# Two stages of a transformer and state-space kernel: other heads on GpSimd, other states turned on TensorE, and smaller pieces at the start of a batch

**Profiler page.** How to read it: one execution, slowest core, us unless ns; L and a number is a source line. 1 busy time by engine, 2 the same in 40 slices (tenths; PEclk the granted TensorE clock), 3 DMA queues, 4 the chain that set the end, 5 groups by cost and what they waited for, 6 DMA issues and landing times. The chain is left out here.

```text
span 6918.5 us, 125391 instructions
## 1 busy us (share of the span) xinstructions
PE 5697.9 (82%) x40354; PEld 3722.8 (54%) x40354; DVE 4890.5 (71%) x6194; ACT 4500.0 (65%) x7106; POOL 3751.5 (54%) x2047
## 2 busy tenths in 40 slices
PE   3688888878888888787733799899899988999999
PEld 3456666555656566565523344444444444666665
DVE  1788888888888888888877688888888884212221
ACT  1788888888888888888811678787878773111111
POOL 2677767767777677676522458566765763000000
PEclk7899999999999999999966899999999999999999
DMA  1212021121211112120022323223322233111110
GB/s 34 40 25 45 22 42 27 24 42 26 42 27 34 31 27 40 25 42 16 11 87 94 110 92 107 105 96 108 105 102 94 98 112 111 31 44 31 40 36 9
DMA packets 374622, 386.46 MB, mean 56 GB/s; under 512 B 223392, under 2 KB 300960, under 8 KB 374064
## 3 DMA queue, kind: packets, MB, share of 16 engines
q1 hardware_dynamic: 374064, 379.00, 19.0%
HBM read 293.58 MB, written 85.33 MB: 55 GB/s over the span
## 5 line engine op out<-in xcount | busy, mean ns | idle before, releaser
L326 DVE CUSTOM_DVE_ANT_0 srow<-srow,ps_s,cur 128x1024 f32<-128x1024 f32 x1024 | 1304.6, 1274 | 317.6 <-PE ps_s L469 272.5
L398 ACT ACTIVATE srow<-srow,nmax 128x1024 f32<-128x1024 f32 x1024 | 1186.1, 1158 | 285.2 <-DVE nmax L326 270.5
L407 ACT COPY AT<-ps_t 128x512 f32<-128x512 f32 x2048 | 1109.2, 593 | 244.6 <-PE ps_t L480 242.8
L480 PE MATMUL ps_t<-ident,srow 128*128 128x128 f32 x8192 | 1135.9, 284 | 17.6 <-ACT AT L407 16.3
L480 PEld LDWEIGHTS ps_t<-ident,srow 128*128 128x128 f32 x8192 | 999.6, 146 | 278.1 <-ACT AT L407 68.2
L469 PE MATMUL ps_s<-K,Q 96*128 96x512 bf16 x2048 | 644.8, 397 | 604.0 <-DVE nmax L326 517.7
L1518 POOL TENSOR_TENSOR c_hc<-c_hs,c_cs 128x1024 f32<-128x1024 f32 x384 | 922.7, 2421 | 365.6 <-PE c_ps_y L1471 217.5
L1471 PE MATMUL c_ps_y<-c_hc,c_ident 128*128 128x512 f32 x2048 | 1010.3, 622 | 63.3 <-POOL c_hc L1518 62.5
L1782 DVE TENSOR_TENSOR_SCAN c_hs<-c_da,c_pd 128x1024 f32<-128x1024 f32 x384 | 868.3, 2279 | 150.2 <-PE c_pd L1457 127.8
L315 DVE SCALAR_TENSOR_TENSOR srow<-ps_p,rho,R 128x1024 f32<-128x1024 f32 x640 | 817.9, 1278 | 0.6 <-ACT ps_p L361 0.6
L227 POOL TENSOR_TENSOR srow<-srow,R 128x1024 f32<-128x1024 f32 x256 | 643.4, 2513 | 47.0 <-POOL srow L225 47.0
(11 more groups left out here) (201 smaller groups left out, 8944.4 us busy)
## 6 DMA issues: line engine op xcount, KB each, us to landing
c_cs<-bc_rows_d SPq DMA_DIRECT2D x256, 512.0 KB, 3.8
c_bs<-bc_rows_d SPq DMA_DIRECT2D x64, 512.0 KB, 4.8
parts_d<-parts SPq DMA_DIRECT2D x65, 384.0 KB, 3.3
K<-parts_d SPq DMA_DIRECT2D x192, 128.0 KB, 4.5
Q<-parts_d SPq DMA_DIRECT2D x384, 64.0 KB, 2.9
ym_d<-c_conv SPq DMA_DIRECT2D x32, 512.0 KB, 2.8
d_ym<-ym_d SPq DMA_DIRECT2D x16, 1024.0 KB, 7.2
xt<-in_x SPq DMA_DIRECT2D x65, 128.0 KB, 3.2
```

The costliest lines, as they stand in the source:

```text
L326: nc.vector.tensor_tensor_reduce(r[:], r[:], ps_s[:], cur[k][:, h:h + 1], BIG, ALU.add, ALU.min, nmax[:, h % NROW:h % NROW + 1]).then_inc( ...
L398: nc.scalar.activation(r[:], r[:], ACT.Exp, scale=-1.0, bias=nmax[:, h % NROW:h % NROW + 1]).then_inc(e_ok, 1)
L407: nc.scalar.copy(AT[h % NAT][:, HG * half:HG * half + HG, :], ps_t[:, half]).then_inc(at_ok, 1)
L480: last = nc.tensor.transpose(ps_t[:, half, i, :], rows_sb[h % NROW][:, j * P:(j + 1) * P], ident[:])
```

**Timings so far.**

| what | value |
|---|---|
| median of 3 runs | 6917.88 us (6911.78 to 6922.61) |
| profiled execution | 6920.26 us, span 6918.5 us |
| PE busy | 5697.9 us (82%) |
| DVE busy | 4890.5 us (71%) |
| ACT busy | 4500.0 us (65%) |
| POOL busy | 3751.5 us (54%) |
| granted TensorE clock, mean | 0.922 |

**Task.**

```python
# attention, 16 heads of 16 columns
attn_scores = jnp.einsum('bihd,bjhd->bhij', q, k) / scale
logits = li[:, :, None, :] + lj[:, None, :, :] + rel_b        # three relations
relation_probs = jax.nn.softmax(logits, axis=-1)
bias = jnp.einsum('bijk,hk->bhij', relation_probs, logical_bias)
attn_scores = attn_scores + gate * bias
out = jnp.einsum('bhij,bjhd->bihd', jax.nn.softmax(attn_scores, axis=-1), v)
...
# mixer, 512 channels, 16 states
dt = jax.nn.softplus(jnp.einsum('blr,dr->bld', dt, dt_proj_w) + dt_proj_b)
dA = jnp.exp(dt[..., None] * A)
dBx = dt[..., None] * Bc[:, :, None, :] * xc[..., None]
def step(h, inp):
    dA_t, dBx_t, C_t = inp
    h = dA_t * h + dBx_t
    return (h, jnp.einsum('bdn,bn->bd', h, C_t))
h0 = jnp.zeros((B, D_INNER, D_STATE), dtype=x.dtype)
_, ys = jax.lax.scan(step, h0, ...)
y = jnp.swapaxes(ys, 0, 1) + Dp * xc
y = y * silu(z)
```

**Modification.** In attention the heads whose factor GpSimd forms are 1, 4, 8, 12 instead of 4, 8, 12, 15; head 1 is formed in the tile before. VectorE now reads one operand of every factor from the PSUM copy `ps_p` (before, heads 0 and 1 read it from SBUF), so the copy comes one head earlier. The copy of the row `cur` goes from VectorE to ScalarE and is made two tiles ahead. Some small steps of GpSimd, ScalarE and TensorE move by a head. In the mixer 10 states instead of 12 are turned, in groups of 2, 3, 3 and 2; of states 4, 8 and 12 GpSimd does the product with C for the second chunk. For state 0 of the first pair a matmul with a row of ones spreads B into PSUM and VectorE multiplies from there (`times_b`), with GpSimd doing the product with C. The step sizes of a batch are made in halves, the ScalarE table is asked for earlier, and the end of the batch before is put in another order.

```diff
-    POOL_HEADS = (4, 8, 12, 15)
+    POOL_HEADS = (1, 4, 8, 12)
...
-    FROM_PSUM = 2
...
-                wait(dve, kap_ok, t + 1)
-                wait(dve, a12_ok, t + 1)
+                wait(dve, cur_ok, t + 1)
                 wait(dve, p_ok, 2 * t)
-                wait(dve, s_ok, H * (t - 1))
-                nc.vector.tensor_scalar(cur[k][:].unsqueeze(1), small[:, bass.ds(t % (2 * NT), 1), :],
-                                        1.0, None, ALU.mult).then_inc(cur_ok, 1)
-                dve.wait_ge(cur_ok, t + 1)
...
             if h == 0:
-                wait(dve, p_ok, 2 * t + 2)
-            elif h == FROM_PSUM:
                 wait(dve, pc_ok, t + 1)
-            p1 = R[k][1] if h < FROM_PSUM else ps_p
             wait(dve, t_ok, 2 * (H * t + h) + 2)
-            nc.vector.scalar_tensor_tensor(r[:], p1[:], rho[:, h:h + 1], R[k][0][:],
+            nc.vector.scalar_tensor_tensor(r[:], ps_p[:], rho[:, h:h + 1], R[k][0][:],
...
+        def act_cur(act, t, k):
+            wait(act, kap_ok, t + 1)
+            wait(act, a12_ok, t + 1)
+            nc.scalar.copy(cur[k][:].unsqueeze(1), small[:, bass.ds(t % (2 * NT), 1), :]).then_inc(cur_ok, 1)
...
+                pool_f(pool, 0, 0, 1)
...
-                if followed(t, pro):
-                    pool_rem(pool, t - 1 + AHEAD)
...
-                    pool_lo(pool, t - 1 + AHEAD)
+                    pool_rem(pool, t - 1 + AHEAD)
...
+                if followed(t, pro):
+                    pool_lo(pool, t - 1 + AHEAD)
...
-                pool_f(pool, t, k, 15)
+                if look:
+                    pool_f(pool, t + 1, 1 - k, 1)
...
-                    elif look:
-                        dve_f(dve, t + 1, 1 - k, 0)
...
+                    if look and u == 15:
+                        dve_f(dve, t + 1, 1 - k, 0)
...
+                for t in range(2):
+                    act_cur(act, t, t)
...
-                    if look and u in (1, 4, 5):
-                        act_rel(act, t + 1, 1 - k, (1, 4, 5).index(u))
-                    if followed(t, pro) and u == 3:
+                    if look and u in (1, 3, 4):
+                        act_rel(act, t + 1, 1 - k, (1, 3, 4).index(u))
+                    if followed(t, pro) and u == 4:
...
-                    if look and u == 9:
+                    if look and u == 8:
                         act_y0(act, t + 1)
-                    if pro and u == 11:
+                    if pro and u == 12:
                         act_d(act, t + AHEAD)
-                    if look and u == 15:
+                    if look and u == 14:
                         act_p(act, t + 1, 1 - k)
+                    if u == 15 and not (isinstance(t, int) and t >= TILES - 2):
+                        act_cur(act, t + 2, k)
...
-                    if pro and u == 10:
+                    if pro and u == 11:
                         pe_g(pe)
-                    if pro and u in (12, 13):
-                        pe_qk_proj(pe, p, om_next, u - 12)
+                    if pro and u in (13, 14):
+                        pe_qk_proj(pe, p, om_next, u - 13)
...
-        ROWS_N = (0, 1, 6, 11)
+        ROWS_N = (0, 1, 4, 8, 12, 15)
         ROWS_T = tuple(n for n in range(NS) if n not in ROWS_N)
...
+        def by_vector(pair, n):
+            return pair == 0 and n == 0
+
+        def by_pool(pair, n, c):
+            return n in ROWS_T or by_vector(pair, n) or c == 1 and n in (4, 8, 12)
+
+        UNITS = [(pair, n, c) for pair in range(PAIRS) for n in range(NS) for c in range(2)]
+        T_UNITS = [u for u in UNITS if u[1] in ROWS_T]
+        B_UNITS = [u for u in UNITS if u[1] in ROWS_N]
+        P_UNITS = [u for u in B_UNITS if not by_vector(*u[:2])]
+        A_UNITS = [u for u in UNITS if u[1] in ROWS_T or by_vector(*u[:2])]
+        HP_UNITS = [u for u in UNITS if by_pool(*u)]
+        HD_UNITS = [u for u in UNITS if not by_pool(*u)]
+        T_ROWS = [(pair, n) for pair in range(PAIRS) for n in ROWS_T]
+        B_ROWS = [(pair, n) for pair in range(PAIRS) for n in ROWS_N if not by_vector(pair, n)]
...
+            def first_row(b):
+                pe.wait_ge(xa_free, NH * CH * b + NH * CH)
+                for n in range(NH):
+                    last = nc.tensor.matmul(bank(n), row0[:], bc[0:NS, n * HALF:(n + 1) * HALF], start=True, stop=True)
+                last.then_inc(b0_ok, 1)
...
-                turn_b(b)
+                first_row(b)
                 project_dt(b, 1)
                 project_z(b, 0)
                 project_z(b, 1)
+                turn_b(b)
...
                 project_dt(b, 2)
+                turn_db(b, 0, 2, 0)
                 project_dt(b, 3)
...
             with pool.Fori(0, B) as b:
-                for i in range(2):
-                    for c in range(2):
-                        times_b(b, 0, i, c)
                 for pair in range(PAIRS):
-                    for n in ROWS_T:
+                    for n in range(NS):
                         for c in range(2):
-                            times_c(b, pair, n, c)
-                            if n + 3 in ROWS_N:
-                                times_b(b, pair, ROWS_N.index(n + 3), c)
-                            if pair == 0 and n >= NS - 2:
-                                times_b(b, 1, n - NS + 2, c)
+                            if n in ROWS_N[:-1]:
+                                times_b(b, pair, ROWS_N[ROWS_N.index(n) + 1], c)
+                            elif n == ROWS_N[-1] and pair + 1 < PAIRS:
+                                times_b(b, pair + 1, ROWS_N[0], c)
+                            if by_pool(pair, n, c):
+                                times_c(b, pair, n, c)
 
         @block.scalar
         def _(act):
...
             def decay(b, pair, n, c):
+                u = (pair, n, c)
                 m = 2 * pair + c
                 if n == 0:
                     act.wait_ge(dt_ok, CH * b + m + 1)
-                    if pair == 0:
-                        act.wait_ge(btc_ok, b + 1)
+                if u in A_UNITS:
+                    late, old = before(u, A_UNITS, 2)
+                    alone(act, h_ok, h_at(b, *old, late=late), act_own)
+                    dst = da[c][:]
+                else:
+                    if pair == 0 and n == 1:
                         act.wait_ge(xa_free, NH * CH * b + NH * CH)
-                dst = da[c][:]
-                if n in ROWS_N:
+                        if c == 0:
+                            alone(act, dbd_ok, 2 * b + 2, act_own)
+                        else:
+                            act.wait_ge(btc_ok, b + 1)
+                            act.wait_ge(sp_h, 3 * NH * (2 * b + 2))
+                    else:
+                        old = (pair, n - 1, c) if n else (pair - 1, NS - 1, c)
+                        alone(act, *clear_at(b, *old), act_own)
                     dst = pd[:, c, :]
-                if n - 1 in ROWS_N and n in ROWS_N:
-                    alone(act, hd_ok, hd_at(b, pair, n - 1, c), act_own)
-                elif n in ROWS_N:
-                    alone(act, h_ok, h_at(b, *back(pair, n, 1), c), act_own)
-                else:
-                    i = ROWS_T.index(n)
-                    alone(act, h_ok, h_at(b, pair if i else pair - 1, ROWS_T[i - 1], c), act_own)
                 nc.scalar.activation(dst, dt[:, m, :], ACT.Exp, scale=a_neg[:, m, n:n + 1]).then_inc(da_ok, 1)
 
...
+                act.preload_act_table_set("natural_log_exp_and_others")
...
+            def log_part(b, m, n):
+
+                k = NH * (2 * b + m) + n
+                if n == 0:
+                    act.wait_ge(xc_ok, CH * b + m + 1)
+                act.wait_ge(pt_ok, NH * (CH * b + m) + n + 1)
+                nc.scalar.activation(dt[:, m, half(n)], bank((6, 2)[m] + n), ACT.Abs).then_inc(sp_h, 1)
+                act.wait_ge(sp_h, 3 * k + 1)
+                nc.scalar.activation(dt[:, m, half(n)], dt[:, m, half(n)], ACT.Exp, scale=-1.0).then_inc(sp_h, 1)
+                act.wait_ge(sp_h, 3 * k + 2)
...
                 bc_copy(b)
-                act.preload_act_table_set("natural_log_exp_and_others")
-                log_part(b, 0)
-                log_part(b, 1)
-                b_copy(b)
+                log_part(b, 0, 0)
+                log_part(b, 0, 1)
+                log_part(b, 1, 0)
                 decay(b, 0, 0, 0)
+                log_part(b, 1, 1)
                 z_copy(b, 0)
                 decay(b, 0, 0, 1)
                 z_copy(b, 1)
+                b_copy(b)
+                decay(b, 0, 1, 0)
                 x_copy(b, 0)
-                decay(b, 0, 1, 0)
                 x_copy(b, 1)
+                decay(b, 0, 1, 1)
                 z_copy(b, 2)
-                decay(b, 0, 1, 1)
-                for part in range(2):
-                    scaled(b, 0, 2, part)
+                scaled(b, 0, 2, 0)
+                scaled(b, 0, 2, 1)
                 z_copy(b, 3)
                 for m in range(2, CH):
                     raw_part(b, m)
```

(158 more changed lines are left out.)

120 lines of the change are left out of this document (53 added, 67 removed).

**Forecast.** The prediction took handovers as the bound, with no engine saturated and VectorE nearest to the path; 6918 - 140 (attention) - 96 (mixer) = 6682 us, forecast as 6685 us, 8 times in 10 between 6590 and 6790 us.

**Outcome.** New time over old: 0.9606, so faster.

The kernel takes 6643.26 us in the median of 4 runs (6638.0 to 6647.32), against 6914.83 us before (6910.79 to 6922.61): a ratio of 0.9606 (95% interval 0.9589 to 0.9622), 272 us less. The profiled execution took 6645.29 us, its span is 6643.5 us. The forecast of 6685 us with the range 6590 to 6790 holds it.

What follows compares the result with a forecast made beforehand.

Steps and rivals of the forecast that it cites:

- 140 (attention): Attention: 2.2 us a tile counted on over 64 tiles, 140 us less.
- 96 (mixer): Mixer: 12 us a batch counted on over 8 batches, 96 us less.
- 3.9 us a tile "at most": Attention: most that cheaper factor rows, the row copy's move and an earlier relation step could save VectorE a tile.
- The factor rows: Attention: two rows a tile at 2171 ns become one on GpSimd and one from PSUM at 1278 ns, saving VectorE 1.8 us.
- the relation wait: Attention: VectorE waits 1.7 us a tile for GpSimd's relation step, which would start a head earlier.
- The third, the row copy with the wait behind it: Attention: the copy leaves VectorE for ScalarE, some 0.4 us a tile with the wait behind it.
- The wait ahead of the score steps: Attention: VectorE stands still 4.6 us a tile for scores, which wait for its step on the head before; no saving counted.
- fewer and better spread turns: Mixer: scans wait 18 us a batch, mostly for turned inputs; 6 to 8 us of these should come back.
- step sizes made in halves: Mixer: step sizes wait 8.6 us a batch for ScalarE; some 5 us of this and the start behind it should return.
- GpSimd's extra products: Mixer: six more input products, 22 instead of 16, add 15 us a batch to GpSimd, which can't all be hidden.
- VectorE nearest to the path in both stages: Attention and mixer: no engine is saturated, handovers set the time, and VectorE is nearest to the path.
- The way feared most: GpSimd limits the mixer from its start, adding 120 us, and attention gives nothing: 7038 us; slower by over 0.2% had chance 0.04.

**Why the forecast of the total held and both of its parts were off.**

The forecast was 6918 - 140 (attention) - 96 (mixer) = 6682 us; 6643 us were measured. Attention gave 278 us instead of 140 and the mixer nothing to speak of instead of 96 (2.7 us in seven batches, and 3.7 us lost in the eighth and what follows). Two errors of opposite sign, 138 and some 96 us, lay in one sum, and that the total came out within 42 us is luck.

The main cause of the measured 272 us is the attention stage: 3241.6 us before, 2963.4 us after. In it, the two factor rows a tile (of 128 query rows) that VectorE formed with both inputs in SBUF became rows read from PSUM (all factor rows 1085.1 us before, 973.7 us after), and its wait of 113.6 us for GpSimd's relation step went (0.2 us after). The two pay in full only together. With GpSimd's heads 1, 4, 8, 12 and the PSUM source alone the stage got 24 us shorter, with the small steps of GpSimd, ScalarE and TensorE moved by a head alone 83 us, with both 251.5 us.

- In attention the prediction added up 3.9 us a tile "at most" and counted on 2.2 us of it, because ScalarE takes over the copy of the row `cur` and stands closer to its limit. Both steps failed. The stage gave 278.2/64 = 4.3 us a tile. Moving the row copy to ScalarE alone made the kernel 48 us faster (forecast: 64 x 0.4 = 26 us). ScalarE did come closer to its limit, busy 2713.1 of 3241.6 us before and 2684.4 of 2963.4 us after, but held nothing back that shows: its idle time ahead of the copies from PSUM fell from 243.5 to 70.0 us.
- Two of the three terms were well sized, but the forecast took them for independent. The factor rows fell by 111.4/64 = 1.7 us a tile (1.8 forecast) and the relation wait by 1.8 us (1.7 forecast). The third, the row copy with the wait behind it, was 61.6/64 = 1.0 us a tile instead of 0.4. The wait ahead of the score steps, which the prediction names at 4.6 us a tile, had no term; it fell by 57.3/64 = 0.9 us. These four are more than the 4.3 us, as other waits took some back. Yet the small steps alone turned much of their gain into a new wait of 140.5 us for GpSimd's factor of head 15, which comes right behind the relation products in GpSimd's queue; with head 1 of the next tile made in that place instead, the wait is gone. And the heads alone, with VectorE 113 us less busy, raised the idle time ahead of the score steps from 316.8 to 387.3 us, with the relation wait untouched at 113.9 us. With the small steps in place the same heads took 113.1 us of work and 55.5 us of idle time from VectorE, and that is the surplus: 168.6 - 23.9 = 145 us more than the heads gave alone.
- Part of this surplus may come from TensorE: for the same matmuls it was busy for 2639.8 us before and 2548.7 us with both parts, at a granted clock of 0.94 and 0.97 on the mean. Whether fewer waits keep the clock up and the clock then shortens waits further was not tried apart. Nor was it tried which of the small steps removes the relation wait.
- For the mixer the prediction said that fewer and better spread turns (scan inputs that TensorE turns) give back 6 to 8 us a batch, a batch being one of eight sequences, and that step sizes made in halves return some 5 us. Gains of about this size came: over seven batches the scans' wait for turned inputs fell from 111.7 to 71.9 us (5.7 us a batch), the wait for step sizes from 59.5 to 39.0 us (2.9), that for the last sums from 23.9 us to none (3.4). The step that failed is that 12 us would be left: the prediction put nothing against them but GpSimd's extra products. VectorE's product for state 0 costs 17.1 us of its own time and 1.8 us idle (2.7 a batch), scans wait 49.3 instead of 16.9 us for ScalarE's decays (4.6) and 27.2 instead of 2.1 us for GpSimd (3.6), and the scan of state 0, with both inputs in SBUF, takes 3138 ns where a scan took 2279 (1.7). These losses are about as large as the gains, and a batch went from 238.8 to 238.4 us.
- The one loss that an experiment sets apart is the start of a batch. ScalarE's decay of state 1 now waits for VectorE's product of state 0 (1.42 us in one batch), and ScalarE's copies and TensorE's projections stand behind it: in that batch the first turned state began 4348.21 - 4284.39 = 63.8 us after the memset that opens it, and 4618.14 - 4560.20 = 57.9 us before the change. With state 0 treated like the other unturned ones and the order of before at the start of a batch, all else as after, a batch took 233.6 us and the kernel 6616.75 us, 31 us less than after by the ratios. So the product with its order eats most of what the rest of the mixer's change brings: 4.7 of 5.1 us a batch. The 5.1 us come from one profile of each kernel, and the unchanged mixer differed by up to 3.5 us a batch between profiles; the 31 us rest on runs that don't overlap (6607.41 to 6617.86 and 6638.0 to 6647.32 us). Even without this idea the mixer stays well short of the 12 us forecast, with 57.7 us of waiting for ScalarE's decays in seven batches; that wait was not tried apart.
- The prediction has VectorE nearest to the path in both stages. In the mixer TensorE is the busiest: 1521.0 of 1671.3 us in seven batches before, where VectorE had 1406.1, and 1468.7 of 1668.6 us after. In five kernels with the same mixer the seven batches took 1648.5 us where TensorE was busy 1496.8 us (mean granted clock 0.94) and 1672.7 us where it was busy 1523.3 us (0.93), while VectorE's busy time differed by 7.3 us at most. Whether TensorE limits the mixer was not tried.
- The way feared most, GpSimd as the mixer's limit with a total of 7038 us, didn't happen. With six of its products a batch given back to VectorE the kernel became no faster (a ratio to before of 0.9643 instead of 0.9606, with intervals that just touch). GpSimd still waits 152.8 us in 900 us of the mixer for the rows that DMA spreads, as before (152.7), and its extra products fit in behind: with as many instructions on GpSimd but without VectorE's product for state 0, scans waited 4.7 instead of 27.2 us for it in seven batches.

**What to carry to other kernels.**

Where several engines of one stage are each over 80% busy, as here, a wait removed from one queue can turn up behind the next operation of the same queue, and edits that each bring little may bring much together: size each edit, then ask what waits next in the same queue. For a change with two independent stages compare each stage with its own term before trusting a total that came out right. An early operation put on the engine that everything behind it needs, here VectorE at the start of a batch, can cost more than its own 1.2 us, as others' work is put in another order for it: here some 31 us in all. And before a few us in one stage of one profile are read as a gain, look how far the same code differs between profiles.

**What the runs showed of the hardware.**

VectorE's operations with two inputs in SBUF got longer while GpSimd worked. In attention the factor row from SBUF took 2104 ns in the mean, with 1273 ns at the least and 3031 ns at the most, and the same operation with one input in PSUM 1278 ns in the mean and 1284 ns at the most. At the start of a batch in the kernel after, the timeline of VectorE and GpSimd shows it side by side:

```profile
4316.68 0.69 DVE L1810 TENSOR_TENSOR c_conv<-c_dt,c_xc 128x512 f32<-128x512 f32 x1
...
4321.16 2.59 DVE L1810 TENSOR_TENSOR c_conv<-c_dt,c_xc 128x512 f32<-128x512 f32 x1
...
4326.69 2.34 DVE L1810 TENSOR_TENSOR c_conv<-c_dt,c_xc 128x512 f32<-128x512 f32 x1 [0.16 <-DVE c_dt L1805]
...
4330.50 3.37 DVE L1850 TENSOR_TENSOR_SCAN c_hs<-c_da,c_db 128x1024 f32<-128x1024 f32 x1
...
4320.85 2.36 POOL L1552 TENSOR_TENSOR c_db<-c_conv,c_bs 128x1024 f32<-128x1024 f32 x1 [38.58 <-DMA c_bs<-bc_rows_d]
4326.13 2.35 POOL L1560 TENSOR_TENSOR c_hc<-c_hs,c_cs 128x1024 f32<-128x1024 f32 x1 [2.93 <-DVE c_hs L1850]
4329.37 2.35 POOL L1552 TENSOR_TENSOR c_db<-c_conv,c_bs 128x1024 f32<-128x1024 f32 x1 [0.89 <-DVE c_conv L1810]
```

The product that takes 0.69 us with GpSimd idle takes 2.59 us when it starts just behind the start of a GpSimd operation that ends at 4320.85 + 2.36 = 4323.21 us, and ends 0.54 us behind it. The next one ends 0.55 us behind GpSimd's operation, and the scan of state 0's second chunk (2.28 us elsewhere, 3.37 us here) 2.15 us behind it. So each ended not quite its own undisturbed time behind GpSimd's operation. The Trainium skill, GPSIMD Engine Reference, section Specifications, says that GpSimd shares its SBUF interfaces with VectorE and that they collide when a VectorE instruction has two SBUF inputs; the trace agrees, with the numbers above. A factor row read from PSUM took 2104 - 1278 = 826 ns less in the mean, though the shortest row from SBUF (1273 ns) was no slower; and VectorE's product with one input in PSUM kept to 1220 to 1222 ns.
